# Early loads of x, late stores of x1, and additions one chunk ahead of their statistics

**Profile.** One profiled execution on the slowest core, in us unless ns is written; L12 is line 12 of the kernel. 1 busy time (PEld: TensorE's weight loads), 2 busy tenths in 40 slices (PEclk: granted clock), 3 DMA queues, 4 the chain that ended last, 5 costly groups with the idle time before them and its releaser, 6 DMA issues.

```text
span 1475.3 us, 71643 instructions
## 1 busy us (share of the span) xinstructions
PE 1251.5 (85%) x30612; PEld 772.4 (52%) x30613; DVE 921.9 (62%) x1215; ACT 583.5 (40%) x755; POOL 683.7 (46%) x511
## 2 busy tenths in 40 slices
PE   0799999911999799868999999999999899999942
PEld 0355455500333233325767677777777676777731
DVE  4466755457666444347767677776777667777742
ACT  1000000022211112024766666666666666665421
POOL 3455444302764495703554545555554555555000
PEclk9999999965999899977999999999999999999975
DMA  9910000046566533553898888989898898989600
GB/s 249 347 50 0 0 0 0 0 146 233 183 215 219 177 108 112 126 94 67 150 163 148 154 158 154 165 152 162 153 163 148 149 161 151 162 155 161 98 13 7
DMA packets 216576, 193.73 MB, mean 131 GB/s; under 512 B 169000, under 2 KB 188930, under 8 KB 216550
## 3 DMA queue, kind: packets, MB, share of 16 engines
q1 hardware_dynamic: 211254, 178.92, 58.6%
q10 hardware_dynamic: 4704, 13.71, 2.4%
q0 software_dynamic: 592, 0.83, 0.2%
HBM read 97.89 MB, written 95.51 MB: 131 GB/s over the span
## 4 chain that ended last, share of the span: by engine, by line
PE 49%; DMA 21%; SPq 14%; issue 7%; DVE 5%; ACT 1%; POOL 1%; ACTq 1%; DVEq 0%; POOLq 0%
PE ps L1352 32%; DMA w_scratch<-images 9%; DMA images<-w_scratch 8%; PE ps L1392 6%; PE ps L1414 6%; SPq L507 6%; SPq L527 4%; PE ps L1404 2%; SPq L517 2%; DMA early<-in_x 2%; DMA images<-in_x 1%; PE ps L1377 1%; SPq L437 1%; DVE images L1118 1%; PE ps L1492 1%
## 5 line engine op out<-in xcount | busy, mean ns | idle before, releaser
L1352 PE MATMUL ps<-mixing,kernels 128*128 128x448 f32 (+1 forms) x1344 | 515.8, 547 | 104.2 <-POOL mixing L689 104.2
L1352 PEld LDWEIGHTS ps<-mixing,kernels 128*128 128x128 f32 (+1 forms) x1344 | 226.1, 169 | 392.6 <-issue 273.1
L689 POOL TENSOR_TENSOR mixing<-images 128x560 f32 (+1 forms) x224 | 273.5, 1251 | 276.1 <-PE ps L1352 130.0
L1404 PE MATMUL ps<-images,early 32*32 32x108 f32 x18560 | 260.9, 263 | 25.1 <-DVE mixing L1214 9.6
L1404 PEld LDWEIGHTS ps<-images,early 32*32 32x32 f32 x18560 | 228.3, 103 | 68.3 <-issue 61.0
L712 POOL COPY windows<-strips 128x640 f32<-128x640 f32 x116 | 81.9, 737 | 379.5 <-PE ps L1377 367.1
L1414 PE MATMUL ps<-images,w 64*64 64x224 f32 x4176 | 239.9, 359 | 0.0
L1185 DVE COPY images<-ps 128x720 f32<-128x720 f32 x177 | 160.7, 908 | 109.1 <-PE ps L1392 108.2
L792 ACT ACTIVATE early<-ps,chan 128x448 f32<-128x448 f32 (+1 forms) x56 | 35.3, 631 | 452.4 <-PE ps L1352 432.6
L1180 DVE COPY images<-ps 128x648 f32<-128x648 f32 x174 | 157.9, 908 | 82.6 <-PE ps L1404 77.5
L1008 DVE TENSOR_TENSOR early<-early,ps 128x448 f32<-128x448 f32 (+1 forms) x112 | 64.4, 616 | 226.5 <-PE ps L1352 226.5
(11 more groups left out here) (104 smaller groups left out, 726.1 us busy)
## 6 DMA issues: line engine op xcount, KB each, us to landing
w_scratch<-images SPq DMA_DIRECT2D x232, 135.0 KB
images<-w_scratch SPq DMA_DIRECT2D x232, 135.0 KB
strips<-g_scratch SPq DMA_DIRECT2D x29, 581.0 KB, 6.0
kernels<-x_scratch SPq DMA_DIRECT2D x58, 232.0 KB, 5.6
x_scratch<-images SPq DMA_DIRECT2D x28, 464.0 KB, 3.2
g_scratch<-images ACTq DMA_DIRECT2D x28, 464.0 KB, 3.4
images<-in_x SPq DMA_DIRECT2D x8, 1568.0 KB, 15.1
early<-in_x SPq DMA_DIRECT2D x28, 448.0 KB, 4.1
```

Of the source, the lines that this page charges most:

```text
L689: nc.gpsimd.tensor_tensor(mixed[:, a, i, :].rearrange("p (r x) -> p r x", r=LINES), lines(images, g, n, one), lines(images, g, n, other), ...
L1352: mm = pe.matmul(conv_ps[a][0:m, i, :], kernel, mixed[:, a, i, ky * W // 2:ky * W // 2 + HALFC], start=(ky == 0), stop=(ky == 2))
L1404: mm = pe.matmul(dst, turned[q, w, c], hats[q, at:at + SLOTS], start=True, stop=True)
```

**Timings so far.**

| | us |
|---|---|
| median of 3 runs | 1478.56 (1476.21 to 1478.84) |
| profiled execution, its own time | 1477.16 |
| its span in the trace | 1475.3 |
| busy: TensorE matmul | 1251.5 (85%) |
| busy: VectorE | 921.9 (62%) |
| busy: GpSimd | 683.7 (46%) |
| busy: ScalarE | 583.5 (40%) |
| TensorE busy, 300 to 325 us | 0.56 of 25 |
| TensorE busy, 325 to 370 us | 7.79 of 45 |
| TensorE busy, 480 to 500 us | 13.02 of 20 |

**Reference program.**

```python
def block0(x, w_bin, w1x1, b1x1, gamma, beta):       # 3x3, then 1x1 convolution
    y = conv(conv(x, w_bin, pad=1), w1x1, pad=0) + b1x1
    y = (y - mean(y, (0, 2, 3))) * rsqrt(var(y, (0, 2, 3)) + 1e-5) * gamma + beta
    return clip(where(y >= 0, y, 0.1 * y), 0, 255)

def block1(x, w_off, b_off, w, b):                   # deformable 3x3 convolution
    offset = conv(x, w_off, pad=1) + b_off           # 18 planes: dy, dx for 9 taps
    return deform_conv2d(x, offset, w, b)            # bilinear samples, zeros outside

x1 = x + block0(_gn(x), ...)
out = x1 + block1(_gn(x1), ...)
```

**Change tried.** Three buffers that are first used in the deformable stage (`reached`, `o_back`, `windows`) become parts of one tile, `spare`, and six chunks of x are loaded into it at the start, beside the two of `x_in`. In the residual stage of the first group only the last four chunks of x1 are stored; the other ten are stored during the second convolution, each ahead of its normalising. The addition of a chunk now comes before the statistics of the chunk before it. The end of the second group's residual stage moves ahead by one chunk, ScalarE makes the deviation before a copy, and it makes the first half of `reach` for unit 2 before `lay(0)` and the second half inside it. The memset of the edge of `o_back` moves from the start to a later place.

```diff
+AHEAD = 6
+EARLY = 4
...
+        spare = sb("spare", [P, n_reached + n_offsets + n_windows])
...
+        x_early = spare[:, 0:AHEAD * CN].rearrange("p (t n) -> p t n", t=AHEAD)
...
@@ SyncE
+            for t in range(AHEAD):
+                load_x(t)
             for a in range(2):
-                load_x(a, a)
+                load_x(AHEAD + a, a)
...
-            with sp.Fori(1, NCH // 2 + 1) as j:
-                for a in range(2):
-                    store_x1(2 * j + a - 2, a)
-                    load_x(2 * j + a, a)
-
-            with sp.Fori(0, NCH // 2 - 1) as j:
-                for a in range(2):
-                    store_x1(NCH + 2 * j + a, a)
-                    load_x(NCH + 2 * j + a + 2, a)
-                    store_offsets(2 * j + a, a)
+            for t in range(AHEAD, NCH):
+                sp.wait_ge(x1_ready, BUFS + t + 1)
+                load_x(t + 2, t % 2)
+                if t >= NCH - EARLY:
+                    store_x1(t, x1_first)
+
+            def store_late(n):
+                store_x1(NCH - 1 - n, x1_late[n - EARLY])
+
+            for n in range(EARLY, EARLY + 2):
+                store_late(n)
+            for k in range(SECOND):
+                if EARLY + 2 + k < NCH:
+                    store_late(EARLY + 2 + k)
+                store_x1(NCH + k, x1_stored[k % 2])
+                load_x(NCH + k + 2, k % 2)
+                store_offsets(k, k % 2)
...
@@ GpSimd
-            nc.gpsimd.memset(o_back[:, :, OBLK:], 0.0).then_inc(blank_clear, 1)
...
             nc.gpsimd.memset(rows.rearrange("p b t n -> p (b t n)"), 1.0).then_inc(ones_set, 1)
+            nc.gpsimd.memset(o_back[:, :, OBLK:], 0.0).then_inc(edges_clear, 1)
...
@@ ScalarE
+            deviation(3 + G, moments[:, 1, 1:2], 1)
             copy_offsets(SECOND, 0)
-            deviation(3 + G, moments[:, 1, 1:2], 1)
...
-            lay(0)
             act.wait_ge(conv_done, BUFS + 2 * G * NCH)
-            reach_of(2, 0, reaches[0], 0)
+            wait_reach(2, 0, 0)
+            for j in range(NJ):
+                reach(2, 0, reaches[0], 0, j)
+            lay(0, lambda j: reach(2, 0, reaches[0], 1, j))
...
@@ VectorE
-                    dve.wait_ge(x_back[a], 16 * (t // 2 + 1))
+                    early_x = isinstance(t, int) and t < AHEAD
+                    if early_x:
+                        dve.wait_ge(x_ahead, 16 * AHEAD)
+                    else:
+                        dve.wait_ge(x_back[a], 16 * (t // 2 + 1))
...
+            def gauge(g):
+                def chunk(i, a):
+                    t, n = g * NCH + i, NCH - 1 - i
                     dve.wait_ge(x1_ready, BUFS + t + 1)
...
-                for a in range(2):
-                    dve.wait_ge(x1_stored[a], 16 * (g + 1) * (NCH // 2))
-
-            with dve.Fori(0, NCH // 2) as j:
-                for a in range(2):
-                    residual(0)(2 * j + a, a)
+                if g == 0:
+                    dve.wait_ge(x1_first, 16 * EARLY)
+                else:
+                    for a in range(2):
+                        dve.wait_ge(x1_stored[a], 16 * (NCH // 2))
+
+            for t in range(NCH):
+                residual(0)(t, t % 2)
+                if t > 0:
+                    gauge(0)(t - 1, t % 2)
+            gauge(0)(NCH - 1, 1)
             end_residual(0)
             normalise_first(0)
             for a in range(2):
                 residual(1)(a, a)
+            for a in range(2):
+                gauge(1)(a, a)
...
                     residual(1)(n + 2, a)
-                elif n == SECOND:
+                    gauge(1)(n + 2, a)
+                if isinstance(n, int) and n == SECOND - 1:
                     end_residual(1)
                     normalise_first(1)
...
-            by_chunks(0, take_offsets(0), second_group)
+            for n in range(NCH):
+                take_offsets(0)(n, n % 2)
+                if n + EARLY < NCH:
+                    dve.wait_ge(x1_late[n], 16)
+                    normalise(0, n + EARLY)
+                second_group(n, n % 2)
```

More of the change, by code:

```diff
@@ L196, in build @@
         mixing = sb("mixing", [P, 2 * MIX * LINES * W // 2 + 2 * CN])
-        reached = sb("reached", [OBACK, NJ, 2, IB * BOTH])
-        o_back = sb("o_back", [OBACK, 2, OBLK + 1])
-        windows = sb("windows", [P, NW, QUADS, Q])
+        n_reached, n_offsets, n_windows = NJ * 2 * IB * BOTH, 2 * (OBLK + 1), NW * QUADS * Q
+        spare = sb("spare", [P, n_reached + n_offsets + n_windows])
+        reached = spare[0:OBACK, 0:n_reached].rearrange("p (j a n) -> p j a n", j=NJ, a=2)
+        o_back = spare[0:OBACK, n_reached:n_reached + n_offsets].rearrange("p (a n) -> p a n", a=2)
+        windows = spare[:, n_reached + n_offsets:].rearrange("p (w g q) -> p w g q", w=NW, g=QUADS)
+        x_early = spare[:, 0:AHEAD * CN].rearrange("p (t n) -> p t n", t=AHEAD)
         taken = [0]
@@ L240, in build @@
         mixed = mixing[:, 0:n_mixed].rearrange("p (a i n) -> p a i n", a=2, i=MIX)
-        reaches = [mixing[0:OBACK, 0:NJ * 2 * IB * BOTH].rearrange("p (j a n) -> p j a n", j=NJ, a=2), reached[:]]
+        reaches = [mixing[0:OBACK, 0:NJ * 2 * IB * BOTH].rearrange("p (j a n) -> p j a n", j=NJ, a=2), reached]
         woff_sb = mixing[:, n_mixed:n_mixed + TAPS * CH].rearrange("p (k m) -> p k m", k=TAPS)
@@ L298, in build @@
         x_back = both("x_back")
+        x_ahead = sem("x_ahead")
+        edges_clear = sem("edges_clear")
         relu_done = sem("relu_done")
@@ L301, in build @@
         x1_seen = sem("x1_seen")
+        x1_first = sem("x1_first")
+        x1_late = [sem(f"x1_late{n}") for n in range(EARLY, NCH)]
         x1_stored = both("x1_stored")
@@ L362, in build @@
         N_BLANK = 16 * (BLANKS + 4)
-        EARLY = 4
         SECOND = NCH - 2
@@ L433, in _ @@
                 sp.sem_inc(out_stored[a], 32)
+                sp.sem_inc(x_back[a], 16 * AHEAD // 2)
             R = H // 4
@@ L441, in _, with load_x, store_x1 @@
                         x_landed_all, 16)
-            def load_x(t, a):
+            def load_x(t, a=None):
                 src = x_v[bass.ds(t // NCH, 1), :, bass.ds((NCH - 1 - t % NCH) * CHUNK, CHUNK), :]
-                sp.dma_start(x_in[:, a, :].rearrange("p (r w) -> p r w", w=W),
-                             src.rearrange("o p r w -> p (o r) w")).then_inc(x_back[a], 16)
-            def store_x1(t, a):
+                to = x_early[:, t, :] if a is None else x_in[:, a, :]
+                sp.dma_start(to.rearrange("p (r w) -> p r w", w=W),
+                             src.rearrange("o p r w -> p (o r) w")).then_inc(x_ahead if a is None else x_back[a], 16)
+            def store_x1(t, stored):
                 g, n = t // NCH, NCH - 1 - t % NCH
@@ L456, in store_x1 @@
                              images[:, bass.ds(g * LEN + (n * CHUNK + FRAME) * PITCH, CHUNK * PITCH)]).then_inc(
-                                 x1_stored[a], 16)
+                                 stored, 16)
             def store_offsets(t, a):
@@ L470, in store_offsets @@
                     sp.dma_start(dst, o_sb[kinds, a, :].rearrange("p (r w) -> p r w", w=W)).then_inc(o_stored[a], 16)
+            for t in range(AHEAD):
+                load_x(t)
             for a in range(2):
-                load_x(a, a)
+                load_x(AHEAD + a, a)
             sp.wait_ge(x_landed_all, 16 * 4 * (G - 1))
-            sp.wait_ge(blank_clear, 2)
+            sp.wait_ge(blank_clear, 1)
             for i in range(BLANKS):
@@ L483, in _ @@
             sp.wait_ge(blank_stored, N_BLANK)
-            with sp.Fori(1, NCH // 2 + 1) as j:
-                for a in range(2):
-                    store_x1(2 * j + a - 2, a)
-                    load_x(2 * j + a, a)
-            with sp.Fori(0, NCH // 2 - 1) as j:
-                for a in range(2):
-                    store_x1(NCH + 2 * j + a, a)
-                    load_x(NCH + 2 * j + a + 2, a)
-                    store_offsets(2 * j + a, a)
+            for t in range(AHEAD, NCH):
[13 more added lines that the diff above has]
+                store_offsets(k, k % 2)
             for a in range(2):
-                store_x1(2 * NCH - 2 + a, a)
+                store_x1(2 * NCH - 2 + a, x1_stored[a])
             for a in range(2):
@@ L604, in _ @@
             for a in range(2):
-                sp.wait_ge(x1_stored[a], 16 * (G * NCH // 2))
+                sp.wait_ge(x1_stored[a], 16 * (NCH // 2))
             load_x1(0, 0)
@@ L883, in _ @@
             store_frames(0)
-            act.wait_ge(blank_clear, 2)
+            act.wait_ge(edges_clear, 1)
             for n in range(NCH):
@@ L1115, in chunk @@
                     dve.wait_ge(relu_done, t + 1)
-                    dve.wait_ge(x_back[a], 16 * (t // 2 + 1))
+                    early_x = isinstance(t, int) and t < AHEAD
[3 more added lines that the diff above has]
+                        dve.wait_ge(x_back[a], 16 * (t // 2 + 1))
                     dve.sem_inc(waits_over, 1)
```

(7 more changed lines are left out.)

**Estimate beforehand.** It took TensorE's wait for the residual stage and the end of group 0 in the second convolution as the touched stretches of the path to the end. 1478.6 - 17 (11 and 6) = 1461.5 us; predicted 1461, range 1454 to 1469.

**Effect.** The kernel now needs 1.1% less time.

| | before | after |
|---|---|---|
| median, us (5 runs each) | 1476.21 (1475.05 to 1478.84) | 1462.62 (1461.46 to 1467.35) |
| ratio, 95% interval | | 0.9891 (0.9875 to 0.9908) |
| span of the profiled execution, us | 1475.3 | 1461.0 |
| residual stage: start of L1097 / L1118 to the first normalising, us | 303.61 to 359.11 = 55.50 | 304.85 to 348.66 = 43.81 |
| TensorE starts the second convolution, us | 362.21 | 351.76 |

The kernel is 1.1% faster by the ratio; the two medians alone give 0.9908, 13.6 us. The two measures lie 0.0017 or 2.5 us apart here and up to 0.0010 in the experiments, so differences of 2 to 3 us in time are not read. Groups and chunks are numbered from 0.

A forecast was written before the change was run, and what follows sets the result against it.

The forecast's parts named there:

- the first term: Residual stage up to TensorE's second convolution: fewer waits on loads of x and one set of statistics fewer, 11 us saved.
- the second: End of group 0 of the second convolution: frame clear one chunk earlier, 7 to 8 us less 1 to 2, leaving 6.
- The chunks' pace: Residual stage: first chunks at VectorE's own about 2.2 us each, from the ninth chunk 2.5 us, waiting for a buffer.
- The last addition: Residual stage: VectorE's last addition of x was to start near 342 instead of 354 us.
- The wait for the early stores: End of the residual stage: the wait for the last of four early stores ends at about the statistics' time.
- The end of group 0: Second convolution: GpSimd's 16.5 us wait for the frame clear and TensorE's slow last chunk shrink, leaving 6 us of gain.
- GpSimd's wait for the stores of g1: End of group 0, before GpSimd's memset: this wait takes back 1 to 2 us of the 7 to 8 saved.
- Late stores: Second convolution: the ten late stores of x1 run under a busy TensorE and should cost nothing.
- ScalarE's order: ScalarE's reordering of its own work was put at about 0 us.

**Why the prediction came out as it did.**

The kernel took 1462.62 us against a forecast of 1461. The forecast gain was 17 us, 11 in the residual stage and 6 at the end of group 0 in the second convolution; measured were 13.6 between the medians. The time came out nearer to the forecast than the gain did because the kernel before was put at 1478.6 us, the median of three runs, and five runs give 1476.21: 2.4 us of the 3.4 us that the gain fell short are hidden there, and that is luck. At TensorE the first term held (10.45 us); of the second 2.1 to 3.0 us were left.

**Main cause.** The gain is mostly the residual stage, 55.50 us before and 43.81 us after, 11.7 of the 13.6 us by which the medians differ. Before the change every pair of chunks waited for loads of x that were issued behind a store of x1. Six chunks loaded early, beside two as before, leave eight additions with nothing to wait for, and the stores made later clear the way for the other loads. Neither part is the cause alone: without the early loads the stage took 46.20 us, with the stores put back 45.63 us, with both undone 53.21 us. Only with both undone does most of the old stage return. The additions made ahead of the statistics count too: with the statistics right behind their own addition again, and both other parts kept, the stage took 46.99 us.

**The chunks' pace.** The forecast took 2.2 us for the chunks loaded early and 2.5 us for the others. Measured were 2.06 us, and (341.19 - 325.42)/6 = 2.63 us from the eighth addition to the last. The last addition was expected near 342 us and began at 341.19.

**The wait for the early stores.** The last of the four stores of x1 left in the stage was to end at about the same time as the statistics; VectorE waited 1.83 us for it. The stage was 11.7 us shorter all the same, but it began 1.24 us later, so 10.45 us arrived at TensorE, of the 11 forecast. The later start is not the early loads' doing: without them the stage also began at 304.59 us, against 303.61 before the change. What it is stays open, with one trace of the kernel before. TensorE's first chunk then took 11.80 instead of 10.82 us from its start to VectorE's taking it, which leaves 9.5. That is TensorE's clock: it had stood still for 55.96 us before the change and for 44.28 us after it, and then the granted clock was 0.50 (1.2 GHz) for the first 4.24 us and 0.82 in the next 2 us after the change, against 0.50 for 2.29 us and 0.79 in the next 2 us before it. Against full speed that loses 2.5 and 1.6 us, 0.9 of the 0.98 us between the two. No step of the forecast had a term for the clock.

**The end of group 0: the step that failed.** GpSimd mixes the last chunk of group 0 for TensorE only when VectorE has cleared the frame rows between the groups. This clear, one chunk earlier, was to save 7 to 8 us, and GpSimd's wait for the stores of g1 (the normalised x1 in DRAM), which stands ahead of group 1, was to take back 1 to 2, leaving 6. The saving was there: VectorE took the last chunk 8.02 us earlier on top of the gain so far. 5.25 us of it are TensorE's hole ahead of that chunk, and nearly all the rest is clock: behind the hole the granted clock had been 0.50 for 4 us and 0.72 for 2 us (2.6 us lost), and without the hole it stays at 1.00. But the wait ahead of group 1 grew from 2.86 to 8.55 us, so 5.7 us were taken back, and 2.1 us of net gain were left at chunk 1 of group 1 (11.60 - 9.54); a wait of 1.13 us ahead of chunk 2 also went. So the term that failed is the wait for the stores of g1, 5.7 us instead of 1 to 2. Some 2.2 us of it are a later issue (2.4 instead of 4.6 us before VectorE takes the last chunk) and 3.7 a later landing. ScalarE issues those stores behind its copy of the last chunk, that copy waits for VectorE, and VectorE is now busy with the end of the other group; and the frame's store took 6.8 us to land instead of 3.1, beside rows of offsets that SyncE stores at the same time. That the rows of offsets are what slows it is argued and not tested. The Trainium skill's page "DMA: Bandwidth & Descriptors" (Queues, rings and completion order) says that each DMA engine takes turns, packet by packet, between the queues that have work for it, SyncE's and ScalarE's among them. The trace agrees in direction: in 478 to 487 us 1232 packets of SyncE's queue ran beside 432 of ScalarE's and the store landed late; in the same place before the change (493 to 499 us) there were 813 packets, all of ScalarE's queue.

The wait is not what sets the end there alone. With those stores issued earlier it vanished, and TensorE waited 10.57 us ahead of chunk 2 instead, for the offsets' way through DRAM, behind which come ScalarE's `reach` (the bilinear weights of the offsets) and GpSimd's `complement` of it; no gain in time is seen (ratio 0.9908 to the kernel before, 0.9891 with the change alone; by the medians 0.9906 and 0.9908). The early end of the second group's residual stage is still needed: with it put back one chunk the kernel took 1470.46 us, against 1475.45 for the kernel before on the same chip, and TensorE ended the convolution 6.2 us later. That is more than the 3.0 us which before and after show between chunk 11 and the end of the convolution (12.51 - 9.54), and part of it is that the rest of the change costs there: chunk 2 then waited 3.05 us instead of 1.13. The likely reason, not tried, is that ScalarE's stores for group 1 now wait for a memset that GpSimd makes only after its own wait, and so run beside the stores of offsets.

**Late stores and ScalarE's order.** The ten stores of x1 moved under a busy TensorE were to cost nothing: chunks of group 0 are 9.02 us apart with them and without. ScalarE's new order (half of `reach` for unit 2 ahead of `lay(0)`) was put at 0: `reach` of unit 2 ends at 638.9 instead of 656.7 us, some 5 us more than the gain so far, and the span from the end of the convolution to the end shrank from 836.4 to 834.6 us. In four runs whose code after that point is the changed kernel's, it was between 830.2 and 837.1 us, so nothing can be read from those 1.8 us. The order was not tested by itself.

**What to carry to other kernels.**

Where a load waits behind a store in one queue and gates a short stage, taking the store out and loading ahead are two ways to the same end: price them together, since the second brings little on top of the first (here 1.8 to 2.4 us of a stage, where the first brings 7.0 to 7.6). Where a hole in an engine is closed by doing a step earlier, follow what that step pushes back on its own engine, and the next chain that ends at the same place: here 5.7 of 8.0 us came back as the wait behind it, and with that taken away a third wait, of 10.57 us, stood ready. And price a hole in TensorE with the clock behind it: here 5.25 us of standing still cost another 2.6 us in the chunk that followed.

**What the runs showed of the hardware.**

Beside rows of offsets stored from SyncE's queue, a 116 KB store of ScalarE's landed in 6.8 us, without them in 3.1 us; whether it is the small rows (992 packets under 512 B against 80) or the added traffic is not shown. Two DMA issues in a row, a store and then a load, cost SyncE 0.86 us from the first to the second in the loop before the change (325.58 to 326.44 us), and 0.39 us in the unrolled code with the stores in the stage (327.15 to 327.54 us). TensorE's granted clock was 0.50 (1.2 GHz) in the first 2 us of work after it had stood still for 5.25, 8.55, 10.57, 44.28 and 55.96 us; after a wait of 1.13 us it was 1.00 (2.4 GHz, 522.22 to 528.00 us before the change).
